# Norm roots as GpSimd powers, and the first unit of the next batch's maxima in front of the output projection, in a post-norm transformer layer

**Profiler page.** How to read it: one execution, slowest core, us unless ns; L and a number is a source line. 1 busy time by engine, 2 the same in 40 slices (tenths; PEclk the granted TensorE clock), 3 DMA queues, 4 the chain that set the end, 5 groups by cost and what they waited for, 6 DMA issues and landing times. The chain is left out here.

```text
span 494.6 us, 10476 instructions
## 1 busy us (share of the span) xinstructions
PE 424.5 (86%) x4008; PEld 337.4 (68%) x4008; DVE 332.8 (67%) x882; ACT 238.8 (48%) x532; POOL 226.9 (46%) x283
## 2 busy tenths in 40 slices
PE   5138688789999999999998999999999988997994
PEld 5136236566798568865897669866887578766984
DVE  3627146773597677857778678757786869676685
ACT  4603561548434843567254843475355821582230
POOL 8305381537434753557244834575264721373040
PEclk9759598899999999999999999999999999999999
DMA  8762850246012710352023610371034310000000
GB/s 282 228 140 78 211 141 1 76 121 138 1 44 79 192 44 5 115 151 65 24 68 103 143 44 25 96 194 45 1 90 127 78 44 0 5 2 23 1 23 22
DMA packets 34755, 40.43 MB, mean 82 GB/s; under 512 B 4240, under 2 KB 28304, under 8 KB 34448
## 3 DMA queue, kind: packets, MB, share of 16 engines
q1 hardware_dynamic: 34704, 39.75, 29.8%
HBM read 27.94 MB, written 11.53 MB: 80 GB/s over the span
## 5 line engine op out<-in xcount | busy, mean ns | idle before, releaser
L998 DVE TENSOR_REDUCE neg_max<-ring 128x2 f32<-128x512 f32 (+3 forms) x176 | 105.8, 635 | 28.5 <-PE ring L689 26.6
L473 ACT ACTIVATE prob<-ring 128x512 f32<-128x512 f32 x192 | 100.9, 612 | 16.0 <-PE ring L710 15.9
L374 POOL TENSOR_TENSOR h_lo<-h_full,h_hi 128x256 fp32r<-128x256 f32 x72 | 53.1, 737 | 106.3 <-ACT h_hi L433 106.3
L384 POOL TENSOR_SCALAR_AFFINE_SELECT prob<-prob 128x512 f32<-128x512 f32 x128 | 83.9, 679 | 34.0 <-ACT prob L473 34.0
L626 PE MATMUL ff<-x1T_hi,wg_lo 128*128 128x256 f32 x288 | 85.7, 297 | 1.2 <-DVE h_full L1014 1.2
L627 PE MATMUL ff<-x1T_lo,wg_hi 128*128 128x256 f32 x288 | 80.3, 279 | 0.0
L628 PE MATMUL ff<-x1T_hi,wg_hi 128*128 128x256 f32 x288 | 80.3, 279 | 0.0
L684 PE MATMUL ring<-mask_b,ident_b 128*128 128x128 bf16 (+2 forms) x176 | 45.0, 256 | 23.4 <-DMA q_stack<-qk_parts_dram 17.6
L481 ACT ACTIVATE gate_t<-ff 128x256 f32<-128x256 f32 x72 | 27.6, 384 | 76.3 <-PE ff L628 73.5
L689 PE MATMUL ring<-k_stack,q_stack 96*128 96x256 bf16 (+3 forms) x512 | 59.6, 236 | 0.0
L738 PE MATMUL ybank<-prob,v_ones 128*32 128x256 f32 (+1 forms) x1024 | 55.3, 338 | 4.2 <-DVE yv L1019 3.6
(11 more groups left out here) (166 smaller groups left out, 956.5 us busy)
## 6 DMA issues: line engine op xcount, KB each, us to landing
q_stack<-qk_parts_dram SPq DMA_DIRECT2D x48, 256.0 KB, 4.4
qk_parts_dram<-parts SPq DMA_DIRECT2D x72, 128.0 KB
k_stack<-qk_parts_dram SPq DMA_DIRECT2D x48, 128.0 KB, 4.3
xt_raw<-xT SPq DMA_DIRECT2D x8, 256.0 KB, 2.8
xz<-x SPq DMA_DIRECT2D x8, 256.0 KB, 2.9
out<-xz SPq DMA_DIRECT2D x7, 256.0 KB, 2.2
prob<-w_gu SPq DMA_DIRECT2D x1, 1152.0 KB, 8.3
yv<-w_gu SPq DMA_DIRECT2D x1, 1024.0 KB, 9.8
```

Source lines behind the costliest of these rows:

```text
L374: pool.tensor_tensor(h_lo[:, n, :], h_full[:, n % RING, :], h_hi[:, n, :].bitcast(F32), ALU.subtract).then_inc(h_lo_done, 1)
L384: pool.affine_select(out=v, in_=v, compare_op=ALU.is_ge, fill=0.0, base=0, pattern=[[0, 2], [HALF, 2], [0, 2], [1, HALF]], channel_multipl ...
L473: act.activation(prob[:, g % RING, u, :], ring[u][:, :], ACT.Exp, scale=SCALE).then_inc(exp_done, 1)
L998: dve.tensor_reduce(neg_max[:, columns.start:columns.stop, i], ring[u % RING][:, 0:len(columns) * keys].rearrange("p (h k) -> p h k", k=keys),
```

**Old kernel.**

| what | before |
|---|---|
| time, median of 3 (lowest, highest) | 496.8 us (494.48, 497.67) |
| the profiled execution: time, span | 496.33 us, 494.6 us |
| mean granted TensorE clock | 0.956 |
| TensorE matmul busy | 424.5 us (86%) |
| VectorE busy | 332.8 us (67%) |
| ScalarE busy | 238.8 us (48%) |
| GpSimd busy | 226.9 us (46%) |
| VectorE row maxima, 176 | 105.8 us |
| GpSimd subtraction of 128x256, 72 | 53.1 us, 737 ns each |
| GpSimd causal mask, 128 | 83.9 us, 679 ns each |
| TensorE's wait for the last first norm | 0.4 us |

**Computes.**

```python
# x: (8, 256, 256); 16 heads of width 16, two query sets; T = D = 256
q = concat([split(x @ Wq1), split(x @ Wq2)]);  k2, v2 = repeat(k, 2), repeat(v, 2)
p = softmax(where(causal, (q @ k2.T) * 0.25, min))
y = p @ v2;  y = y[:16] - sigmoid(x @ Wlam) * y[16:]
x = layernorm(x + merge(y) @ Wo)          # (z - mean) / sqrt(var + 1e-5), per token
vals = top_k(x @ router.T, 2);  comb = sum(softmax(vals))
mlp = lambda g, u, d: (silu(x @ g.T) * (x @ u.T)) @ d.T
x = layernorm(x + mlp(shared, inner 1024) + mlp(routed, inner 128) * comb)
```

**Patch.** The root of either norm is no longer made on VectorE. GpSimd computes var + eps, raises it to -0.5 with one power over the two columns of a batch (one column for each tile of the last batch's second norm), and makes the first norm's shift; ScalarE and VectorE wait for it. VectorE keeps the statistics and, for the second norm, the scaling, which moves behind the evacuation of group 5 (group 4 before). On TensorE the first unit of the next batch's maxima moves from behind the output projection to in front of it, and VectorE's reduction of it from behind the statistics of the first norm to in front of add_input.

```diff
-NEWTON = 3
-LN_STEPS = 2 * TT + 3 + (TT + 1) * NEWTON
-NORM1_STEPS = LN_STEPS + 1
+LN_STEPS = 2 * TT
+NORM1_STEPS = LN_STEPS
+SCALE_STEPS = 4
+SCALE_GROUP, SCALE_UNIT = 3, 2
+LAST_STEPS = 3
...
+            def first_scale(b):
+                base = b * SCALE_STEPS
+                pool.wait_ge(attn_step, (b + 1) * ATTN_STEPS)
+                if not is_first(b):
+                    pool.wait_ge(x1_done, b * TT)
+                pool.tensor_scalar(ln_t[:, 0, 0, :], ln_mv[:, 0, :, 1], 1.0, EPS, ALU.mult, ALU.add).then_inc(norm1_scale, 1)
+                pool.tensor_scalar(ln_t[:, 0, 2, :], ln_mv[:, 0, :, 0], -1.0, 0.0, ALU.mult, ALU.add).then_inc(norm1_scale, 1)
+                pool.wait_ge(norm1_scale, base + 2)
+                pool.tensor_tensor(ln_t[:, 0, 1, :], ln_t[:, 0, 0, :], minus_half[:, :], ALU.pow).then_inc(norm1_scale, 1)
+                pool.wait_ge(norm1_scale, base + 3)
+                pool.tensor_tensor(ln_shift[:, :], ln_t[:, 0, 2, :], ln_t[:, 0, 1, :], ALU.mult).then_inc(norm1_scale, 1)
+
+            def second_scale(b):
+                pool.wait_ge(norm2_step, (b + 1) * LN_STEPS)
+                if not is_first(b):
+                    pool.wait_ge(out_done, b * TT)
+                pool.tensor_scalar(ln_t[:, 1, 0, :], ln_mv[:, 1, :, 1], 1.0, EPS, ALU.mult, ALU.add).then_inc(norm2_scale, 1)
+                pool.wait_ge(norm2_scale, 2 * b + 1)
+                pool.tensor_tensor(ln_t[:, 1, 1, :], ln_t[:, 1, 0, :], minus_half[:, :], ALU.pow).then_inc(norm2_scale, 1)
...
             def iteration(i, has_next, has_prev, has_last):
                 if has_next:
                     split_xt(i + 1)
+                if has_prev:
+                    first_scale(i - 1)
+                if has_next:
                     for n in range(QK_JOBS):
                         rest_part(i + 1, n)
                         third_part(i + 1, n)
...
                     causal(i, range(g, g + 1))
+                    if has_last and g == SCALE_GROUP:
+                        second_scale(i - 2)
...
-            h_rests(B - 1, range(FF_UNITS))
+            first_scale(B - 1)
+            h_rests(B - 1, range(SCALE_UNIT))
+            second_scale(B - 2)
+            h_rests(B - 1, range(SCALE_UNIT, FF_UNITS))
+            for t in range(TT):
+                one = slice(t, t + 1)
+                pool.wait_ge(last_norm_step, LAST_STEPS * (t + 1))
+                if t == 0:
+                    pool.wait_ge(out_done, (B - 1) * TT)
+                pool.tensor_scalar(ln_t[:, 1, 0, one], ln_mv[:, 1, t, 1:2], 1.0, EPS, ALU.mult, ALU.add).then_inc(last_scale, 1)
+                pool.wait_ge(last_scale, 2 * t + 1)
+                pool.tensor_tensor(ln_t[:, 1, 1, one], ln_t[:, 1, 0, one], minus_half[:, one], ALU.pow).then_inc(last_scale, 1)
...
             def first_norm(b):
 
-                act.wait_ge(attn_step, (b + 1) * ATTN_STEPS)
+                act.wait_ge(norm1_scale, (b + 1) * SCALE_STEPS)
...
+            def first_scores(b):
+                pe.wait_ge(stack_loaded, (b + 1) * (16 * STACK_LOADS))
+                s_unit(b, 0)
+
             def iteration(i, has_next, has_prev, has_last):
                 if i == 2:
                     pe.wait_ge(mlp_w_lo_done, W_DOWN)
-                pe.wait_ge(stack_loaded, (i + 1) * (16 * STACK_LOADS))
+                if not has_prev:
+                    first_scores(i)
                 for u in range(S_UNITS):
-                    s_unit(i, u)
+                    if u > 0:
+                        s_unit(i, u)
...
                 yT_job(i)
                 if has_next:
                     v_job(i + 1, 1)
+                    first_scores(i + 1)
                 wo_job(i)
...
-            def norm_half(which, step, settle):
-                settle()
-                step(dve.tensor_scalar(ln_t[:, which, 0, :], ln_mv[:, which, :, 1], EPS, 0.5, ALU.add, ALU.mult))
-
-            def norm_seed(which, step, settle):
-
-                seed = ln_i[:, which, :]
-                settle()
-                step(dve.tensor_scalar(seed, ln_t[:, which, 0, :].bitcast(I32), 1, None, ALU.logical_shift_right))
-                settle()
-                step(dve.tensor_scalar(ln_t[:, which, 1, :].bitcast(I32), seed, -1.0, RSQRT_SEED, ALU.mult, ALU.add))
-
-            def norm_newton(which, step, settle):
-
-                half_var, r, a = ln_t[:, which, 0, :], ln_t[:, which, 1, :], ln_t[:, which, 2, :]
-                settle()
-                for t in range(TT):
-                    step(dve.scalar_tensor_tensor(a[:, t:t + 1], r[:, t:t + 1], r[:, t:t + 1], half_var[:, t:t + 1], ALU.mult, ALU.mult))
-                settle()
-                step(dve.scalar_tensor_tensor(r, a, 1.5, r, ALU.subtract, ALU.mult, reverse0=True))
-
-            def first_norm_step(n, step, settle):
-
-                if n == 0:
-                    norm_mean(0, step, settle)
-                elif n == 1:
-                    norm_half(0, step, settle)
-                elif n == 2:
-                    norm_seed(0, step, settle)
-                elif n < NEWTON + 3:
-                    norm_newton(0, step, settle)
-                else:
-                    settle()
-                    step(dve.scalar_tensor_tensor(ln_shift[:, :], ln_mv[:, 0, :, 0], -1.0, ln_t[:, 0, 1, :], ALU.mult, ALU.mult))
...
-                norm_half(1, step, settle)
-                norm_seed(1, step, settle)
-
-            def second_norm_end(b, step, settle):
-                settle()
+
+            def second_norm_end(b):
+                dve.wait_ge(norm2_scale, 2 * (b + 1))
...
-                settle()
-                step(dve.tensor_scalar(half_var, ln_mv[:, 1, t, 1:2], EPS, 0.5, ALU.add, ALU.mult))
-                settle()
-                step(dve.tensor_scalar(ln_i[:, 1, one], half_var.bitcast(I32), 1, None, ALU.logical_shift_right))
-                settle()
-                step(dve.tensor_scalar(r.bitcast(I32), ln_i[:, 1, one], -1.0, RSQRT_SEED, ALU.mult, ALU.add))
-                for _ in range(NEWTON):
-                    settle()
-                    step(dve.scalar_tensor_tensor(a, r, r, half_var, ALU.mult, ALU.mult))
-                    settle()
-                    step(dve.scalar_tensor_tensor(r, a, 1.5, r, ALU.subtract, ALU.mult, reverse0=True))
-                settle()
-                dve.tensor_scalar(z, z, ln_mv[:, 1, t, 0:1], r, ALU.subtract, ALU.mult).then_inc(out_done, 1)
+                dve.wait_ge(last_scale, 2 * (t + 1))
+                dve.tensor_scalar(z, z, ln_mv[:, 1, t, 0:1], ln_t[:, 1, 1, one], ALU.subtract, ALU.mult).then_inc(out_done, 1)
...
-                for u in range(S_UNITS):
+                if not has_prev:
+                    row_max(i, 0)
+                else:
+                    norm_mean(0, *before)
+                for u in range(1, S_UNITS):
                     row_max(i, u)
                     if has_prev:
 
-                        if u < NEWTON + 4:
-                            first_norm_step(u, *before)
...
-                        elif g <= NEWTON:
-                            norm_newton(1, *norm2)
-                        elif g == NEWTON + 1:
-                            second_norm_end(i - 2, *norm2)
+                        elif g == SCALE_GROUP + 2:
+                            second_norm_end(i - 2)
...
                 yT_second(i)
+                if i + 1 < B:
+                    row_max(i + 1, 0)
                 add_input(i)
                 norm_stats(0, xz[i % X_SLOTS], *attn)
...
-            for n in range(NEWTON + 4):
-                first_norm_step(n, *first)
+            norm_mean(0, *first)
...
-                if 1 < n < NEWTON + 2:
-                    norm_newton(1, *norm2)
-                if n == NEWTON + 2:
-                    second_norm_end(B - 2, *norm2)
+                if n == SCALE_UNIT + 2:
+                    second_norm_end(B - 2)
```

More of the change, by code:

```diff
@@ L86 @@
 EPS = 1e-5
-RSQRT_SEED = float(0x5F3759DF - 0x400000)
 F32 = mybir.dt.float32
@@ L91 @@
 BF16 = mybir.dt.bfloat16
-I32 = mybir.dt.int32
 ALU = mybir.AluOpType
@@ L145, in build_layer @@
         ln_shift = sb("ln_shift", [P, TT])
-        ln_i = sb("ln_i", [P, 2, TT], I32)
+        minus_half = sb("minus_half", [P, TT])
         gate_t = sb("gate_t", [P, RING, T])
@@ L207, in build_layer @@
         attn_step = sem("attn_step")
+        norm1_scale, norm2_scale = sem("norm1_scale"), sem("norm2_scale")
+        last_scale = sem("last_scale")
         gu_full, gate_th_done, gate_done, h_done, h_hi_done, h_lo_done = (sem(n) for n in ("gu_full", "gate_th_done", "gate_done", "h_done", "h_hi_done", "h_lo_done"))
@@ L337, in _ @@
             pool.memset(v_ones[:, :, :, HEAD_DIM:V_COLS], 0.0).then_inc(const_step, 1)
-            pool.wait_ge(const_step, STACKS + 4)
+            pool.memset(minus_half[:, :], -0.5).then_inc(const_step, 1)
+            pool.wait_ge(const_step, STACKS + 5)
             for m in (ident, ident_b):
@@ L1112, in last_tile @@
```

(1 more changed line is left out.)

**Outcome.**

| what | before | after |
|---|---|---|
| time, median (lowest to highest) | 495.64 us (494.11 to 497.67, 4 runs) | 481.44 us (480.87 to 483.24, 4 runs) |
| profiled execution: time, span | 496.33, 494.6 us | 481.01, 479.3 us |

A forecast was written before the change was run, and what follows sets the result against it. TensorE was taken to bound the middle batches, with VectorE running solid in the last batch's maxima. Terms of 3.2 + 1.2 + 0.3 = 4.7 us off 496.8 gave about 492.1 us, range 488.8 to 496.3 us.

The forecast's parts named there:

- the step that failed: Batches before the last: Newton steps taken off VectorE buy nothing, since VectorE waits for TensorE there.
- each of the seven boundaries: Before each output projection: the first unit of maxima fills TensorE's gap, 0.46 us at each of seven, 3.2 us.
- The moved unit in the middle batches: Before the output projection: the 0.46 us unit goes into TensorE's 0.70 us wait, saving 0.46 us a boundary.
- The last batch's maxima: VectorE runs solid there; norm steps and a reduction leave, TensorE becomes the bound soon: 1.2 us gained.
- The end: Last tile, half-variance to scaled root: 1.91 us becomes an estimated 1.6 us, 0.3 us gained.
- The round trip to GpSimd: Last tile's root: VectorE to GpSimd and back, two GpSimd operations on one column, estimated at 1.6 us for all.
- the last batch's first norm: In front of the MLP: about breaks even, TensorE's wait there being only 0.4 us.
- The way to the other side: If one power takes 4 us: probabilities held up 2.7 us in six batches, end norms over 2 us each; about 514 us.

The follow-up runs named there:

- the power alone: The changed kernel with the first unit of maxima and its reduction back behind the output projection and the statistics: 489.10 us, ratio 0.9860.
- the moved unit alone: The kernel before with only the first unit of maxima and its reduction moved forward, Newton steps kept on VectorE: 492.11 us, ratio 0.9928.

**Why the prediction was wrong in size, and what made the kernel faster.**

The direction was right, the size was not: 4.7 us were forecast, 14.2 us came, outside the range of 488.8 to 496.3 us.

1. The main cause, and the step that failed. The prediction said that Newton steps taken off VectorE "buy nothing" in the batches before the last, since VectorE waits for TensorE there, and counted each of the seven boundaries alike. That was read from a middle batch and carried over to all. For batches 2 to 6 it holds: with the power alone they became 0.03 to 0.12 us shorter. Batch 1 has no such cover: no batch is ready for the down projection yet, so between the units of its maxima TensorE has only the next projections, and VectorE's norm steps set its pace. They were also longer than the 0.34 us a pair of a quiet stretch: 1.26 and 1.24 us while a GpSimd instruction ran. Such collisions came in a middle batch too (1.07 us for a step of 0.16), and there TensorE had the down projection to do and did not wait; how much batch 1 would lose to Newton steps without collisions was not measured. TensorE waited 0.72, 1.43 and 0.73 us for the reductions behind them, and its clock then fell to 1.2 GHz. This iteration went from 55.5 to 48.9 us, 6.6 of the 14.2 us, where 0.5 was forecast. It was shown by changing only the first norm of batch 0, whose root is made in that iteration, one norm of sixteen: that iteration became 3.8 us shorter, no other moved by more than 0.15 us, and the kernel took 492.7 us against 495.5. The rest of the 6.6 us is not the Newton steps: about 1.2 us is the low clock at batch 0's output projection, in front of batch 1's maxima, and 1.5 us the moved unit; the next point has both.

2. A cost that the sum did not hold: TensorE's clock. In the profile before, two stretches at the end of batch 0 and in batch 1's maxima ran at 1.2 GHz after idle time; their matmuls look 100% busy. With unread matmuls put into the waits and nothing else changed, the iteration with batch 1's maxima became 2.7 us shorter, at 1.00 of the clock from 68 to 100 us (ratio for the whole kernel 0.9961, 0.9942 to 0.9980). Of this, 1.2 us lie at batch 0's output projection, and the rest is part of the 3.8 us of the Newton steps, whose waits made the clock fall. With the power and a held clock the iteration took 50.5 us, 2.3 less again, and with the moved unit as well 48.9. In the profile of the whole change both falls are gone: the second with its waits, the first though most of its waits stayed (see below). By the point estimates the clock is also most of why the two parts do not add up: by their ratios the moved unit alone brought 3.6 us and the power alone 6.9, both 14.0 us. Either part alone still showed low-clock stretches at the first and the last output projection; with these waits filled, the power alone took 487.15 us, ratio 0.9811 (0.9777 to 0.9845), against 0.9860 (0.9832 to 0.9889) without; the intervals overlap, but the trace has the 1.26 and 0.90 us in the two projections' places. The remaining piece is the order: in batch 1, at full clock, TensorE waited 0.91 us for the first reduction, because it stood behind add_input and the statistics, and the move removes that wait too. So the moved unit gave 1.5 us in batch 1 where 0.46 was forecast.

3. The moved unit in the middle batches: right. 0.46 us a boundary was forecast; with the unit moved and the Newton steps kept they became 0.38 to 0.53 us shorter each, and the gap before the output projection went from 0.70 to 0.24 us, as with the whole change. The five middle batches together gave 3.0 us with the whole change.

4. The last batch's maxima: right within 0.4 us. Forecast 1.2 + 0.46 us, measured 1.3.

5. The end: mis-sized, 0.3 us forecast and 3.7 measured. The round trip to GpSimd was put at 1.6 us for the last tile, and took 0.95 (0.19 for var + eps, 0.55 for the power, the rest hand-offs), where Newton took 1.91 from its first instruction. It counts twice, since the two tiles follow each other on VectorE: 7.99 us became 6.11. The term also left out the last MLP, where a wait of TensorE of 1.15 us stood in the profile, for an MLP unit that VectorE did behind the statistics and seed of another batch's norm. And the last batch's first norm, called even, gave 0.6 us: from the addition of the input to VectorE's part of the transposed result (x1T_lo) 6.61 us became 6.02. The power makes all of it: without the moved unit, and with unread matmuls in the waits so that the clock stayed up, this last stretch was 3.65 us shorter than before.

6. The way to the other side, a power of 4 us, did not come: it takes 0.69 us for two columns, and with var + eps fits into the 1.3 us that GpSimd had between two groups of masks.

Not settled: which idle time makes the clock fall in a given execution. The first fall was at 79 us before, at 74 with the unit move alone, and absent with the whole change, though TensorE still waited 2.2 and 1.19 us there. The change's gain of about 1.2 us at this place is seen in one profile; with unread matmuls in the wait there, the whole change took 481.9 us against 481.4, so its times show no sign of a fall in other executions. Why the clock stayed up is open.

**What to carry to other kernels.**

In a software pipeline, price a change in every iteration by itself: the first and last ones lack the filler work that hides an engine in the middle, and one of them can hold half of the gain. Look at the longest instance of a small instruction and not its median (Newton step: 210 ns median, 1133 ns longest), and at the granted clock behind every wait of TensorE, since a stretch at half clock can look fully busy. When two changes each remove part of the same idle time, test them together as well as apart.

**What the runs showed of the hardware.**

A GpSimd power on 128 partitions took 0.69 us for two columns and 0.55 us for one, where an addition or product took 0.19 to 0.20. A VectorE instruction with two SBUF operands on one column went from 0.21 to 1.13 us when it met a GpSimd instruction of 1.18 us. Matmuls of 256 columns started 0.115 us apart at 2.4 GHz and 0.215 us apart at 1.2 GHz, and matmuls whose result nobody reads, put into waits, kept the clock up and made the kernel 1.9 us faster.
